# Token-shift stage: the order of the 32-row products in groups 1 to 3

## The chip, the cores and the metric

The kernel runs on one core of a Trainium2 chip. The metric is the device time of one execution in microseconds (us). All data are float32.

## The reference, cut to what matters

The program is one layer: a mixture of 8 experts on x, an attention-like block of the RWKV kind on its result, a second mixture of 16 experts. The change lies in the first part of the attention block, the token shift, whose x is the mixture's result (1024 tokens by 256 channels, for two sequences):

```python
xshift = jnp.pad(x, ((0, 0), (1, 0), (0, 0)))[:, :t]
xx = xshift - x
xxx = x + xx * time_maa_x
m = jnp.tanh(xxx @ time_maa_w1).reshape(b, t, 4, LORA_MIX)     # LORA_MIX = 32
m = jnp.einsum('btfl,flc->fbtc', m, time_maa_w2)
mw, mk, mv, mr = (m[0], m[1], m[2], m[3])
xw = x + xx * (time_maa_w + mw)
xk = x + xx * (time_maa_k + mk)
xv = x + xx * (time_maa_v + mv)
xr = x + xx * (time_maa_r + mr)
r = (xr @ W_r).reshape(b, t, H, HEAD)
k = (xk @ W_k).reshape(b, t, H, HEAD)
v = (xv @ W_v).reshape(b, t, H, HEAD)
ww = time_decay + jnp.tanh(xw @ time_decay_w1) @ time_decay_w2
```

Each of the four tensors mw, mk, mv, mr is a product over only 32 values: those are the 32-row products. A recurrence over time follows, then the second mixture.

## The kernel before

The program is a row of stages with a common end between some of them: the first mixture (to about 225 us), `mix_and_project`, which holds the token shift (to about 335 us), the recurrence (to about 595 us), the second mixture and the final sum.

`mix_and_project` goes over the 1024 time steps in NI = 4 groups (0 to 3) of 256 steps; with two sequences that is 512 columns, one PSUM bank. Channels lie on partitions, in KC = 2 halves of 128. TensorE (PE) works through a list of jobs. Each job fills one bank of a ring of six (`pw0` to `pw5`): job n takes bank n % 6, and must wait until job n - 6 has been read out of it (`taken_by`, line 738). PE never leaves this order. The jobs, with i the group:

- `turn` (two, one for each sequence): transposes the rows that VectorE has summed (`res`). ScalarE (ACT) copies them to `qT`.
- `mix`: the 128 low-rank columns. ScalarE applies tanh, into `mix`.
- `shift`, f, c: the 32-row product of tensor f (0 w, 1 k, 2 v, 3 r), half c of the channels. Its weights and its data lie on partitions 32f to 32f + 31, and it works on those 32 rows of the array alone (line 816, `tile_position`). VectorE takes it: one SCALAR_TENSOR_TENSOR (line 962), and after both halves of a tensor one add (line 968). The semaphore `moved` counts these takings, `shifted_ready` the finished tensors.
- `r`, `k`, `low`, `v`, `dec`: the projections of the shifted tensors. `r` and `k` go out through ScalarE, `v` through VectorE, `low` through a tanh on ScalarE into `dlow`, `dec` (which needs `dlow`) through an exp.

VectorE takes the tensors in the order SHIFT_ORDER = (3, 1, 0, 2), both halves of each, in every group. Its own program for group i is: sums for `turn` of group i + 1, the eight takings and four adds, the differences for group i + 1 (which need both `turn`s to be in `qT`), then `v` and the bounded rates of group i - 1. In PE's list the jobs of group i stand as `mix` i, `r` and `k` of group i - 1, the eight `shift` of group i, `turn` of group i + 1, `low`, `v`, `dec` of group i - 1. Group 0 has an order of its own, and the list for i = 1 has no `r` and `k`, as they went ahead. Group 3 has no `turn` behind it.

Of the kernel before, what the change touches and what calls it, by code (L numbers as in the profile page):

```python
# [17 lines left out]
KC = D // P  # L18
# [667 lines left out]
def mix_and_project(nc, d, t):  # L686


    NI = 4
# [4 lines left out]
    SHIFT_ORDER = (3, 1, 0, 2)  # L694
# [3 lines left out]
    with ExitStack() as ctx:  # L698
# [29 lines left out]
        jobs = [("turn", 0, b) for b in range(B)]  # L728
# [3 lines left out]
        for i in range(1, NI + 1):  # L732
            jobs += [("mix", i)] if i < NI else []
            jobs += pair("r", i - 1) + pair("k", i - 1) if i > 1 else []
            jobs += [("shift", i, f, c) for f in SHIFT_ORDER for c in range(KC)] if i < NI else []
            jobs += pair("turn", i + 1) if i + 1 < NI else []
            jobs += [("low", i - 1), ("v", i - 1, 0), ("v", i - 1, 1), ("dec", i - 1, 0), ("dec", i - 1, 1)] if i else []
        number = {job: n for n, job in enumerate(jobs)}
# [1109 lines left out]
def program(nc, d, out):  # L1848
    with ExitStack() as ctx:
# [50 lines left out]
        with ExitStack() as wkv_ctx:  # L1900
            chunked = [P, SEQ // CH, KC, B, CH]
            r_all, k_all = (wkv_ctx.enter_context(nc.sbuf_tensor(n, chunked, F32)) for n in ("r_all", "k_all"))
            t["r_all"], t["k_all"] = r_all[:], k_all[:]
            t["rate"] = wkv_ctx.enter_context(nc.sbuf_tensor("rate", [P, NT, D], F32))
            t["v_all"] = t["acc"][:].rearrange("p (j b) c -> p j b c", b=B)
            with nc.sbuf_tensor("qT", [P, KC, B, 1 + SEQ], F32) as qT:
                t["qT"] = qT
                mix_and_project(nc, d, t)
            own["h_stored"] = [sem(f"h_stored{i}") for i in range(HL)]
            t["cw"] = {n: wkv_ctx.enter_context(nc.sbuf_tensor("cw_" + n, shape, F32)) for n, shape in (  # L1910
                ("wr", [P, KC, E2]), ("br", [P, E2]),
                ("cond_col", [P, KC, B]), ("bp_col", [P, KC]))}
            t["cw"]["loads_in"] = sem("cw_loads_in")
            wkv_sync, wkv_tensor, wkv_scalar, wkv_gpsimd, wkv_vector = recurrence(nc, d, t, wkv_ctx)
# [86 lines left out]
```

## Time and profile before

| | us |
|---|---|
| time, median of 3 runs | 983.87 |
| lowest and highest | 981.31, 987.32 |
| the profiled execution's own time | 980.73 |
| its span | 979.1 |
| PE busy | 844.3 |
| VectorE busy | 402.1 |
| token-shift stage, its part of the span | about 230 to 335 |

The rows further down come from one profiled execution. A row of the timeline gives the start and the length in us, the engine, the line of the kernel, the operation, output and inputs by name (bank and buffer numbers left out), the shapes, and how many instructions are merged in the row. In brackets stands how long the engine was idle ahead of the row and what ended that. A float32 product is two matmul instructions. Matmuls are pipelined, so the length of a row has the tail of its last one in it.

### The profile page before, as it was taken

The numbers are of one execution on the slowest core, as the hardware profiler recorded it, in microseconds if no ns is written. First come the engines' busy times: TensorE is split into PE (matmuls) and PEld (weight loads), VectorE is DVE, ScalarE is ACT, GpSimd is POOL, SyncE is SP. The second block draws the span as 40 slices with busy tenths as digits, with TensorE's granted clock in tenths as the row PEclk, the third lists the DMA queues.
The fourth block names the chain that finished last, engine by engine and source line by source line (L and its number), as shares of the span: only waits on it lengthen the run. The fifth ranks groups of instructions, "written<-read, shape, count | busy, mean of one in ns | idle before, by whom it ended". The sixth has DMA issues, their size and how long they took to land.

```text
span 979.1 us, 15043 instructions
## 1 busy us (share of the span) xinstructions
PE 844.3 (86%) x4805; PEld 678.2 (69%) x4805; DVE 402.1 (41%) x1191; ACT 301.4 (31%) x803; POOL 254.0 (26%) x478
## 2 busy tenths in 40 slices
PE   5999389956899988999998753999999999999990
PEld 3655279842445456777777643999999999999990
DVE  0364124326875457778778853011111111111115
ACT  1111022211221375666654341223323223323220
POOL 1037712237300201222223201123222222222220
PEclk9999779996889999999999955899999999999995
DMA  7534069964100200000000006899999999999937
GB/s 265 182 124 172 27 218 355 350 217 134 54 1 1 61 5 1 6 12 6 12 12 12 17 16 216 327 350 333 352 341 334 340 338 343 347 342 345 341 139 263
DMA packets 74978, 178.94 MB, mean 183 GB/s; under 512 B 17731, under 2 KB 44694, under 8 KB 62774
## 3 DMA queue, kind: packets, MB, share of 16 engines
q1 hardware_dynamic: 61542, 148.91, 42.4%
q0 software_dynamic: 9456, 25.83, 7.6%
q10 hardware_dynamic: 3936, 3.68, 1.3%
q8 instruction: 20, 0.33, 0.1%
q14 instruction: 24, 0.20, 0.1%
HBM read 153.61 MB, written 24.77 MB: 182 GB/s over the span
## 4 chain that ended last, share of the span: by engine, by line
PE 41%; DVE 8%; DMA 6%; ACT 4%; issue 3%; POOL 2%; SPq 1%; DVEq 0%; POOLq 0%; ACTq 0%
PE b_yp L513 15%; PE b_hp L504 14%; DMA b_xr<-tokens,b_token 4%; PE wkv_pm L1159 3%; PE wkv_pa L1181 2%; DVE wkv_A L1570 2%; ACT wkv_rp L1379 1%; ACT wkv_yn L1417 1%; PE wkv_pz L1196 1%; PE b_tp L493 1%; DMA b_bb<-in_b 1%; DMA both<-picked 1%; PE wkv_pf L1218 1%; DVE wkv_state L1585 1%; DMA cw_br<-in_br 1%
## 5 line engine op out<-in xcount | busy, mean ns | idle before, releaser
L504 PEld LDWEIGHTS b_hp<-b_xT,b_wa 128*128 128x128 f32 x1504 | 180.1, 197 | 6.9 <-issue 3.7
L504 PE MATMUL b_hp<-b_xT,b_wa 128*128 128x128 f32 x1504 | 180.8, 280 | 3.8 <-DMA b_bb<-in_b 3.2
L543 ACT ACTIVATE b_hT<-b_hp,b_ba 128x128 f32<-128x128 f32 x376 | 102.3, 383 | 250.7 <-PE b_hp L504 250.7
L513 PE MATMUL b_yp<-b_wb,b_hT 128*128 128x256 f32 x752 | 169.9, 379 | 0.0
L513 PEld LDWEIGHTS b_yp<-b_wb,b_hT 128*128 128x128 f32 x752 | 139.3, 190 | 17.0
L604 POOL DMA_INDIRECT picked<-b_yo,b_dest x47 | 46.9, 997 | 254.9 <-DVE b_token L573 229.3
L554 DVE COPY b_xT<-b_tp 128x256 f32<-128x256 f32 x47 | 20.0, 425 | 166.5 <-PE b_tp L493 166.5
L563 DVE TENSOR_TENSOR b_yo<-b_yp,b_bb 128x256 f32<-128x256 f32 x47 | 20.0, 425 | 146.7 <-PE b_yp L513 146.7
L1159 PE MATMUL wkv_pm<-span,rate 128*128 128x512 f32 x128 | 63.3, 625 | 3.8 <-ACT wkv_right L1361 2.0
L1570 DVE COPY_PREDICATED wkv_A<-pick,wkv_pa 128x256 f32<-128x256 int32 x80 | 44.1, 552 | 41.0 <-PE wkv_pa L1181 38.9
L610 POOL DMA_INDIRECT b_xr<-tokens,b_token x47 | 45.4, 966 | 43.8 <-DVE b_token L573 29.7
L1498 POOL TENSOR_TENSOR wkv_newton<-wkv_seed 128x4 f32<-128x4 f32 x48 | 11.5, 239 | 158.8 <-DVE wkv_seed L1621 156.3
L1181 PEld LDWEIGHTS wkv_pa<-wkv_rp,wkv_kq 128*128 128x128 f32 x384 | 46.4, 192 | 5.8 <-issue 5.7
L119 POOL DMA_INDIRECT rows<-x_tok,a_row x32 | 31.4, 980 | 66.2 <-DVEq L338 56.8
L1181 PE MATMUL wkv_pa<-wkv_rp,wkv_kq 128*128 128x128 f32 x384 | 48.2, 275 | 0.0
L504 PEld LDWEIGHTS a_hp<-a_xT,a_wa 128*128 128x128 f32 x312 | 41.6, 200 | 8.9 <-issue 3.8
L504 PE MATMUL a_hp<-a_xT,a_wa 128*128 128x128 f32 x312 | 44.2, 287 | 3.0 <-DMA a_wb<-in_W2e 1.7
L513 PE MATMUL a_yp<-a_wb,a_hT 128*128 128x256 f32 x156 | 40.8, 386 | 0.0
L1159 PEld LDWEIGHTS wkv_pm<-span,rate 128*128 128x128 f32 x128 | 22.6, 197 | 25.4 <-issue 15.9
L597 POOL DMA_DIRECT2D outs<-a_yo x39 | 21.2, 544 | 71.4 <-DVE a_yo L561 71.4
L902 POOL DMA_INDIRECT gb<-outs,a_row x32 | 32.5, 1015 | 22.1 <-DVE res L926 11.7
L554 DVE COPY a_xT<-a_tp 128x256 f32<-128x256 f32 x39 | 16.6, 425 | 50.3 <-PE a_tp L493 50.3
(287 smaller groups left out, 1252.7 us busy)
## 6 DMA issues: line engine op xcount, KB each, us to landing
b_wa<-in_W SPq DMA_DIRECT2D x47, 1024.0 KB
b_wb<-in_W SPq DMA_DIRECT2D x47, 1024.0 KB
a_wa<-in_W1e SPq DMA_DIRECT2D x39, 256.0 KB, 3.6
a_wb<-in_W2e SPq DMA_DIRECT2D x39, 256.0 KB, 4.5
b_bb<-in_b SPq DMA_DIRECT2D x47, 128.0 KB
rows<-zero SPq DMA_DIRECT2D x1, 4992.0 KB, 28.6
a_xr<-rows SPq DMA_DIRECT2D x39, 128.0 KB, 4.1
outs<-a_yo POOLq DMA_DIRECT2D x39, 128.0 KB, 3.9
```

The costliest lines, as they stand in the source:

```text
L119: pool.indirect_dma_start(d["rows1"], bass.IndirectOffsetOnAxis(t["a_row"][:, k, tt:tt + 1], 0), t["x_tok"][:, tt, :], None).then_inc(rows ...
L504: last = nc.tensor.matmul(hp[b % 2][:, c // 4, c % 4, :], wa[b][:, k, c * P:(c + 1) * P], xT[b][:, k, :], start=(k == 0), stop=(k == KC - 1))
L513: last = nc.tensor.matmul(yp[b % 2][:, 0:D], hT[b][:, c, :], wb[b][:, c, :], start=(c == 0), stop=(c == C - 1))
L543: last = nc.scalar.activation(hT[b][:, c, :], hp[b % 2][:, c // 4, c % 4, :], ACT.Relu, bias=ba[b][:, c:c + 1])
L554: nc.vector.tensor_copy(xT[b][:].rearrange("p k n -> p (k n)"), tp[0][:, 0:D]).then_inc(xT_ready, 1)
L597: pool.dma_start(outs[bass.ds(s, 1), :, :].rearrange("s p c -> (s p) c"), yo[b][:]).then_inc(stored[b], 16)
L604: pool.indirect_dma_start(outs, bass.IndirectOffsetOnAxis(dest[b][:, 0:1], 0), yo[b][:], None).then_inc(stored[b], 16)
L610: pool.indirect_dma_start(xr[b][:], None, d["tokens2"], bass.IndirectOffsetOnAxis(token[b][:, 0:1], 0)).then_inc(rows_in[b], 16)
L902: pool.indirect_dma_start(gb[q][:, k, :], None, d["outs1"], bass.IndirectOffsetOnAxis(t["a_row"][:, k, tile:tile + 1], 0)).then_inc(got[q] ...
L1159: nc.tensor.matmul(pm[s % 2][:], rate[:, B * c + b, kk * P:(kk + 1) * P], span[:, side, :], start=True, stop=True).then_inc(masks_done, 1)
L1181: last = nc.tensor.matmul(pa[u % 2][:, place_l, c * CH:(c + 1) * CH], keys, rp[par][:, l, c * B + b].rearrange("p h n -> p (h n)"), start= ...
L1570: ins = nc.vector.copy_predicated(A[b][:].rearrange("p h (n s m) -> p h n s m", s=2, m=m)[:, :, :, 1, :], pick[:, l, :].bitcast(I32).rearr ...
```

## The change

One line of PE's list. The eight `shift` jobs of groups 1, 2 and 3 stood tensor by tensor (3 first half, 3 second half, 1 first half, and so on). Now the first halves of 3, 1, 0, 2 come first and then the second halves in the same order. Group 0 keeps its order, and so does everything that VectorE, ScalarE and the other engines do. What PE waits for ahead of a job follows from the list: a job waits for the one six places ahead of it, which is now another one.

```diff
         for i in range(1, NI + 1):
             jobs += [("mix", i)] if i < NI else []
             jobs += pair("r", i - 1) + pair("k", i - 1) if i > 1 else []
-            jobs += [("shift", i, f, c) for f in SHIFT_ORDER for c in range(KC)] if i < NI else []
+            jobs += [("shift", i, f, c) for c in range(KC) for f in SHIFT_ORDER] if i < NI else []
             jobs += pair("turn", i + 1) if i + 1 < NI else []
```

PE's program for group 2, from the sixth shift product on, reads the same before and after, since a row shows the bank and not the tensor. `pw4` and `pw5` are the banks of the two `turn`s (line 806), and `moved` is the count of VectorE's takings.

```order
L816 MATMUL pw1<-mix0,maa2 128x512 [waits mix_ready,rk_ready]
L816 MATMUL pw2<-mix0,maa2 128x512 [waits mix_ready,moved]
L816 MATMUL pw3<-mix0,maa2 128x512 [waits mix_ready,moved]
L806 MATMUL pw4<-ident,res0 128x128 [waits sum_step,moved]
L806 MATMUL pw4<-ident,res1 128x128 [waits sum_step]
L806 MATMUL pw5<-ident,res2 128x128 [waits sum_step,moved]
L806 MATMUL pw5<-ident,res3 128x128 [waits sum_step]
L829 MATMUL pw0<-shifted10,dw1 64x512 [waits shifted_ready,moved]
L835 MATMUL pw1<-wv,shifted12 128x256 [waits shifted_ready,moved]
```

The value of `moved` that each of these rows waits for is what moves, with the taking that reads its bank. VectorE's takings of group 2 (`shifted03` is tensor 3, `shifted01` tensor 1, `shifted00` tensor 0, `shifted02` tensor 2), before and after:

```order
-L962 SCALAR_TENSOR_TENSOR shifted03<-pw3,vec,xx0 128x512
+L962 SCALAR_TENSOR_TENSOR shifted03<-pw0,vec,xx0 128x512
 L968 TENSOR_TENSOR shifted03<-shifted03,qT 128x1024
-L962 SCALAR_TENSOR_TENSOR shifted01<-pw4,vec,xx0 128x512
-L962 SCALAR_TENSOR_TENSOR shifted01<-pw5,vec,xx0 128x512
+L962 SCALAR_TENSOR_TENSOR shifted01<-pw3,vec,xx0 128x512
+L962 SCALAR_TENSOR_TENSOR shifted01<-pw1,vec,xx0 128x512
 L968 TENSOR_TENSOR shifted01<-shifted01,qT 128x1024
-L962 SCALAR_TENSOR_TENSOR shifted00<-pw0,vec,xx0 128x512
-L962 SCALAR_TENSOR_TENSOR shifted00<-pw1,vec,xx0 128x512
+L962 SCALAR_TENSOR_TENSOR shifted00<-pw4,vec,xx0 128x512
+L962 SCALAR_TENSOR_TENSOR shifted00<-pw2,vec,xx0 128x512
```

`pw4`, the bank of the first `turn`, was read by the third taking and is now read by the fifth; `pw5`, read by the fourth before, is now read by the seventh, the first of tensor 2, which stands behind these rows. Group 1 is the same with `pw2` and `pw3`.

In group 3 no `turn` stands behind the shift products, and PE's next banks are `pw0` for `low` and `pw1` for the first `v`. VectorE's takings there (`shifted13` and so on, the same tensors in the other buffer):

```order
-L962 SCALAR_TENSOR_TENSOR shifted11<-pw0,vec,xx1 128x512
-L962 SCALAR_TENSOR_TENSOR shifted11<-pw1,vec,xx1 128x512
+L962 SCALAR_TENSOR_TENSOR shifted11<-pw5,vec,xx1 128x512
+L962 SCALAR_TENSOR_TENSOR shifted11<-pw3,vec,xx1 128x512
 L968 TENSOR_TENSOR shifted11<-shifted11,qT 128x1024
-L962 SCALAR_TENSOR_TENSOR shifted10<-pw2,vec,xx1 128x512
-L962 SCALAR_TENSOR_TENSOR shifted10<-pw3,vec,xx1 128x512
+L962 SCALAR_TENSOR_TENSOR shifted10<-pw0,vec,xx1 128x512
+L962 SCALAR_TENSOR_TENSOR shifted10<-pw4,vec,xx1 128x512
 L968 TENSOR_TENSOR shifted10<-shifted10,qT 128x1024
-L962 SCALAR_TENSOR_TENSOR shifted12<-pw4,vec,xx1 128x512
+L962 SCALAR_TENSOR_TENSOR shifted12<-pw1,vec,xx1 128x512
```

`pw0` moved from the third taking to the fifth, `pw1` from the fourth to the seventh.

## Rows read from the trace of the kernel before

**Rows 1.** The page: the span, and busy time by engine.
```profile
span 979.1 us, 15043 instructions
...
PE 844.3 (86%) x4805; PEld 678.2 (69%) x4805; DVE 402.1 (41%) x1191; ACT 301.4 (31%) x803; POOL 254.0 (26%) x478
```

**Rows 2.** The view of waits, 250 to 335 us: total, times, longest (us).
```profile
DVE shifted L962 <- PE pw L816: 16.2, 3, 8.6
```

**Rows 3.** The timeline of PE, groups 1 to 3.
```profile
261.32 1.97 PE L806 MATMUL pw<-ident,res 128*128 128x128 f32 x8
263.90 3.35 PE L829 MATMUL pw<-shifted,dw 128*64 128x512 f32 x4 [0.61 <-DVE shifted L962]
...
281.14 3.94 PE L816 MATMUL pw<-mix,maa 32*128 32x512 f32 x16
285.89 1.32 PE L806 MATMUL pw<-ident,res 128*128 128x128 f32 x8 [0.80 <-DVE shifted L962]
288.47 3.68 PE L829 MATMUL pw<-shifted,dw 128*64 128x512 f32 x4 [1.26 <-DVE shifted L962]
292.07 4.70 PE L835 MATMUL pw<-wv,shifted 128*128 128x256 f32 x16
...
307.02 3.94 PE L816 MATMUL pw<-mix,maa 32*128 32x512 f32 x16
311.76 1.93 PE L829 MATMUL pw<-shifted,dw 128*64 128x512 f32 x4 [0.80 <-DVE shifted L962]
313.62 3.72 PE L835 MATMUL pw<-wv,shifted 128*128 128x256 f32 x16
...
331.29 1.89 PE L841 MATMUL pw<-dw,dlow 65*128 65x256 f32 x8
```

**Rows 4.** The timeline of VectorE, the takings and adds of groups 1 to 3.
```profile
263.10 1.40 DVE L962 SCALAR_TENSOR_TENSOR shifted<-pw,vec,xx 128x512 f32<-128x512 f32 x2
...
265.68 1.40 DVE L962 SCALAR_TENSOR_TENSOR shifted<-pw,vec,xx 128x512 f32<-128x512 f32 x2
...
268.26 1.22 DVE L931 TENSOR_TENSOR xx<-qT 128x1024 f32<-128x1024 f32 x1
...
282.30 1.61 DVE L962 SCALAR_TENSOR_TENSOR shifted<-pw,vec,xx 128x512 f32<-128x512 f32 x2 [4.92 <-PE pw L816]
...
287.67 1.40 DVE L962 SCALAR_TENSOR_TENSOR shifted<-pw,vec,xx 128x512 f32<-128x512 f32 x2
...
290.25 1.40 DVE L962 SCALAR_TENSOR_TENSOR shifted<-pw,vec,xx 128x512 f32<-128x512 f32 x2
...
308.18 1.61 DVE L962 SCALAR_TENSOR_TENSOR shifted<-pw,vec,xx 128x512 f32<-128x512 f32 x2 [8.58 <-PE pw L816]
...
313.55 1.41 DVE L962 SCALAR_TENSOR_TENSOR shifted<-pw,vec,xx 128x512 f32<-128x512 f32 x2
...
316.13 1.40 DVE L962 SCALAR_TENSOR_TENSOR shifted<-pw,vec,xx 128x512 f32<-128x512 f32 x2
```

**Rows 5.** The tile view of `shifted`: durations in ns (least, median, most).
```profile
L962 DVE SCALAR_TENSOR_TENSOR shifted<-pw,vec,xx x32: 740/745/751, 237.8 to 316.8; 128x512 f32<-128x512 f32 x32
```

**Rows 6.** The timeline of ScalarE, the copy behind group 1's first `turn`.
```profile
262.47 0.60 ACT L851 ACTIVATE qT<-pw 128x512 f32<-128x512 f32 x1 [7.61 <-PE pw L806]
```

**Rows 7.** Stretches: length, busy us of PE, PEld, DVE, ACT, POOL, granted clock, DMA.
```profile
260.00:266.80 6.80, 6.19 (x14) 2.31 (x12) 6.73 (x9) 1.20 (x2) 5.37 (x5) 0.50 0.30 93
287.30:294.10 6.80, 5.63 (x9) 2.41 (x10) 6.70 (x9) 1.13 (x2) 0.00 (x0) 0.50 0.00 0
311.70:335.00 23.30, 21.77 (x73) 13.21 (x74) 11.09 (x17) 5.96 (x10) 0.39 (x2) 1.00 0.00 1
```

**Rows 8.** The timeline of PE where the next stage begins.
```profile
334.65 9.00 PE L1159 MATMUL wkv_pm<-span,rate 128*128 128x512 f32 x16 [1.47 <-PEq L698]
```

**Rows 9.** Stretches of L816 alone: length, PE, PEld, granted clock, DMA.
```profile
281.10:283.10 2.00, 1.96 (x12) 0.91 (x12) 1.00 0.00 0
236.30:238.30 2.00, 1.98 (x4) 0.66 (x4) 1.00 0.22 72
```

## The prediction

> **What bounds the kernel now.** The page comes first. TensorE (PE) is busy for 844.3 us of a span of 979.1 us, 86% [rows 1]. That share is an average over stages with different limits, and the change touches one stage only, the token-shift stage, about 230 to 335 us into the span. So I went to that stage. The view of waits, cut to it, says who holds whom there: VectorE (DVE) stood still for 16.2 us in three waits for L816, the 32-row shift products, once for 8.6 us [rows 2]. That reads as if the shift products were slow. The timeline says otherwise. From the start of `low` in group 2 at 288.47 us PE runs `low`, `v`, `dec`, `mix`, `r`, `k` and the shift products of group 3 up to 307.02 us without a gap worth naming, and in group 3 it runs from `v` at 313.62 us to the last `dec` at 331.29 us, whose end closes the stage [rows 3]. So there is a chain that crosses engines once per group: the shift products start; DVE needs one after the other of them (its part is 10 us long: 282.30 to the end of the row at 290.25 plus the add behind it [rows 4]); PE must wait for DVE before it may overwrite a bank; and from `low` on PE alone is the path to the next group. The next stage starts for every engine behind a common end of this one: PE's first row there stands at 334.65 us and ended a wait for its own block start [rows 8]. What makes `low` late makes the end late.
>
> **What the change does to the path.** No instruction is added or removed: 8 products in each of 3 groups stand in another order in PE's program, and six banks go round. Before, the product six jobs ahead of the first `turn` was the first half of tensor 1, which DVE takes third; now it is the first half of tensor 0, which it takes fifth. For the second `turn` it was DVE's fourth and is now its seventh. In the rows of the order this is the bank that DVE reads: `pw4` and `pw5` of group 2 move from third and fourth place to fifth and seventh. `low` itself waited for the fifth; its own bank is now free earlier, but it is queued behind the second `turn`.
>
> Group 1. DVE's seventh taking begins with the row at 265.68 us, and one such operation lasts 745 ns [rows 4, 5], so the second `turn` may start at 266.43 us, about 266.48 with the 0.05 us that lie between such an end and PE's start (the fifth ends at 263.10 + 0.745 = 263.84, `low` starts at 263.90 [rows 3, 4]). One `turn` is half of the row at 261.32 us, whose eight matmuls last 1.97 us with the tail of the last, about 0.86 us at the clock of that place. `low` then starts at about 267.34 us in place of 263.90: **3.4 us later**.
>
> Group 2. The seventh taking begins at 290.25 us and ends at 290.99; `turn` at 291.05, and `low` at 291.9 in place of 288.47 us [rows 3, 4]: **3.4 us later** (3.0 if PE has its full clock there).
>
> Group 3 has no `turn`. `low` waited for DVE's third taking and now waits for its fifth: 313.55 + 0.745, so 314.35 us in place of 311.76. `v` waited for the fourth and now waits for the seventh: 316.13 + 0.745, so 316.93 us in place of 313.62 [rows 3, 4]. `low` fits between them at full clock (1.93 us). **3.3 us later.**
>
> Together 10.1 us. What stands behind the waiting PE, and who waits for it: the second `turn` feeds ScalarE (ACT), which copies its columns, and DVE forms the next differences from them. ACT's copy began 1.15 us after PE's first `turn` and lasts 0.60 us [rows 3, 6]. With `turn` at 266.48 us the copy ends at 268.23, and DVE's differences stood at 268.26 us [rows 4]: just in time. If that cover were gone it would cost a few tenths on DVE, which has 4.9 us (group 2) and 8.6 us to spare before the next shift products. The other end of the reordering costs nothing: the second half of tensor 3 is now fifth, but it uses the same 32 rows as the first half and lay behind it anyway; the last product waits for DVE's third taking instead of its second (0.7 us later), and DVE wants it some 5 us after that. ScalarE's table load, the gathers on GpSimd and the transfers of the next stage do not change place.
>
> **The clock.** In the stretch 260.0 to 266.8 us the granted clock was 0.50, and again in 287.3 to 294.1 us; in 311.7 to 335 us it was 1.00 [rows 7]. These are the two levels of 1.2 and 2.4 GHz; each half stretch came after PE had stood in gaps around few 32-row products and `turn`s. What it costs is in the rows: `low` lasts 1.93 us at full clock (311.76), 3.68 us at half (288.47) and 3.35 us in group 1; `v` 3.72 us and, partly at half, 4.70 us [rows 3]. So group 2 loses 1.75 + 0.98 = 2.7 us to it now, group 1 1.4 us, group 3 nothing. After the change PE's gaps are longer in all three. Groups 1 and 2 are throttled already, and the throttled stretch now covers more waiting and less work or the reverse; between 0 and 2.7 us each, I take 1.4 for group 1 (no change) and the mean of both, 2.1, for group 2 (0.6 less than now). In group 3 the seventh product waits for DVE's first taking (308.18 + 0.745) and is over at about 309.9 us; between it and `low` at 314.35 PE has the eighth alone: a gap like those of groups 1 and 2, so I expect a half-clock stretch there that was not there. Nothing if it doesn't come; if it does, `low` at 3.6 us ends 1.0 us behind the release of `v`, and `v` loses 0 to 3.6 us. I take 2.0 in all, near the loss of group 2. The clock's sum is 0 - 0.6 + 2.0 = **1.4 us**, bounds -4.9 (no loss anywhere, and `turn` 0.4 us shorter twice) and +5.9 (group 1 like group 2, +1.3; group 3 +4.6).
>
> Sum: 10.1 + 1.4 = 11.5 us. The profiled execution took 980.73 us, and would take 992.2; the median of the three runs, 983.87 us, lies 3.1 us above it, and with the same 11.5 us it becomes **995.4 us**.
>
> **What packing could give.** Products on different row groups can run side by side. A pair of products on the same 32 rows (group 0) takes 1.98 us for its four matmul instructions. In group 2 PE started twelve instructions, six products, in the 2.0 us from 281.10, although they stand in the program as pairs on the same rows [rows 9]. So three row groups already run side by side, each with its two halves behind each other, and the rest of the 3.94 us is waiting for DVE. DVE begins right behind the first product in either order and is never held by the later ones. I cost the gain at nothing.
> The Trainium skill, page "TensorE: Matmul & The Clock Gate", Part 3 ("The mechanism"), holds that matmuls keep program order in start and end; by that rule the old order would make a chain of five steps and the new one two, and that result is the second rival below. Its section "Measured speedup vs the span model" gives 3.07 times for four 32-row tiles, which speaks against my forecast. The trace disagrees with the order rule here: six products in 2.0 us can't be had from pairs that wait for each other.
>
> **Rivals.**
> 1. The delay is hidden: PE's work from `low` on waits somewhere for DVE or ACT anyway, so 3.4 us disappear in each group. Not slower, 984 us. It decides if some wait of that length stands behind `low`. The rows show PE without such a gap from 288.47 to 307.02 and from 313.62 to the end [rows 3], so 8%. Half of it (only group 3, which has nothing behind it but PE's own work, counts: 3.3 us and some clock) gives 988 us, 10%.
> 2. Strict order on PE: the old block is five steps of about 0.99 us (half of 1.98), the new one two, so 2.9 us per group, 8.9 us in all, if the block's end and not DVE sets what follows: 975 us. Against it stand the six products in 2.0 us and PE's waits, which end with DVE's row [rows 3, 9]: 4%.
> 3. The clock takes more: a half-clock stretch falls on `low` and all of `v` in groups 1 and 3, +5.9 instead of +1.4: 1000 us. For it: both groups with gaps of this kind were throttled [rows 7]. 14%.
>
> **How the numbers follow.** Forecast 64%, with a range of its own of 992 to 998 us. The bounds above give 989 (10.1 - 4.9) to 1000 us (10.1 + 5.9). Leaving out the second rival, the fully hidden case and a little of both tails leaves about 2 in 10: 988 to 1001 us. A difference of over 1% is about what a measurement of this kernel can tell from no change, so the line to slower is 993.7 us, close under my forecast. Of the 64% I put 45 above it, all 14 of the clock case and 1 of the rest: slower 60%. Faster is the second rival alone, 4%. The rest, 36%, is within 1%.
>
> **What the profile of the changed kernel would show.** PE's `low` rows stand 3.4 us later behind the shift products in groups 1 and 2; PE's waits for DVE of some 1.7 us ahead of the second `turn` and ahead of `low` of group 3 are new; DVE's row of twelve takings and adds keeps its 10 us. The stage's end moves from 334.65 us to about 346, and everything behind it by the same. The granted clock of the first 10 us behind group 3's shift products falls below 1.00. I am wrong if `low` is late but the next shift products are not, if the shift block gets clearly shorter and DVE starts earlier, or if group 3 keeps its clock and the stage moves by less than 10 us.

## The result and the profile after

| | before | changed |
|---|---|---|
| median, us (6 runs each) | 988.27 | 998.86 |
| lowest and highest | 981.31, 990.06 | 994.85, 1004.15 |
| the profiled execution's span | 979.1 | 1000.8 |

The recorded ratio is 1.0142, 95% interval 1.0109 to 1.0175: the kernel became slower by about 1.4%. It is not the quotient of the two medians, which gives 1.0107 (10.6 us). In a second comparison, further down, the ratio was 1.0117 (1.0089 to 1.0144). The forecast was 11.5 us on 983.87, 1.17%; both intervals hold it. The median of 998.86 us lies 3.5 us above the forecast of 995.4. That is 0.9 us above the range that the forecast itself had, 992 to 998 us, and inside the wide one of 988 to 1001 us.

The page's span and busy time of the changed kernel, which answer to [rows 1]:

```profile
span 1000.8 us, 15043 instructions
...
PE 856.1 (86%) x4805; PEld 682.9 (68%) x4805; DVE 402.9 (40%) x1191; ACT 301.3 (30%) x803; POOL 252.4 (25%) x478
```

The same number of instructions, and the busy time of VectorE and ScalarE is within 1 us of before; PE's is 11.8 us longer. The view of waits of the changed kernel, 262 to 353 us (total, times, longest):

```profile
DVE shifted L962 <- PE pw L816: 13.5, 2, 8.6
...
PE pw L816 <- DVE shifted L962: 6.4, 4, 1.7
...
PE pw L806 <- DVE shifted L962: 4.9, 4, 1.5
...
PE pw L829 <- DVE shifted L962: 1.5, 1, 1.5
```

The same view of the kernel before, 250 to 335 us, has for the shift products:

```profile
PE pw L816 <- DVE shifted L962: 1.3, 1, 1.3
```

VectorE still waits for the shift products, 8.6 us at most, as in [rows 2]. What grew is PE's side: it waits for VectorE 12.8 us in nine waits, four of them ahead of `turn`s (L806) and four ahead of shift products. Before there were five such waits of 4.8 us together: this one, and the four in [rows 3], ahead of one `turn` row and of each `low`.

The timeline of PE, changed kernel. It answers to [rows 3] and [rows 8]:

```profile
261.99 2.08 PE L816 MATMUL pw<-mix,maa 32*128 32x512 f32 x12 [0.78 <-ACT mix L857]
...
270.89 1.12 PE L806 MATMUL pw<-ident,res 128*128 128x128 f32 x4 [0.51 <-DVE shifted L962]
273.47 1.12 PE L806 MATMUL pw<-ident,res 128*128 128x128 f32 x4 [1.46 <-DVE shifted L962]
274.51 3.67 PE L829 MATMUL pw<-shifted,dw 128*64 128x512 f32 x4
...
292.16 3.08 PE L816 MATMUL pw<-mix,maa 32*128 32x512 f32 x14
...
299.49 1.12 PE L806 MATMUL pw<-ident,res 128*128 128x128 f32 x4 [1.46 <-DVE shifted L962]
302.07 1.12 PE L806 MATMUL pw<-ident,res 128*128 128x128 f32 x4 [1.46 <-DVE shifted L962]
303.11 3.16 PE L829 MATMUL pw<-shifted,dw 128*64 128x512 f32 x4
...
320.17 3.08 PE L816 MATMUL pw<-mix,maa 32*128 32x512 f32 x14
...
327.49 3.67 PE L829 MATMUL pw<-shifted,dw 128*64 128x512 f32 x4 [1.46 <-DVE shifted L962]
331.10 4.61 PE L835 MATMUL pw<-wv,shifted 128*128 128x256 f32 x16
...
353.00 8.99 PE L1159 MATMUL wkv_pm<-span,rate 128*128 128x512 f32 x16 [1.46 <-PEq L698]
```

The eight transposes of the two `turn`s stood in one row behind the shift products. Now they are two rows, 2.58 us apart, and `low` (L829) comes behind the second. The timeline of VectorE, which answers to [rows 4], has what they wait for:

```profile
272.67 1.40 DVE L962 SCALAR_TENSOR_TENSOR shifted<-pw,vec,xx 128x512 f32<-128x512 f32 x2
274.11 1.23 DVE L968 TENSOR_TENSOR shifted<-shifted,qT 128x1024 f32<-128x1024 f32 x1
275.25 1.23 DVE L931 TENSOR_TENSOR xx<-qT 128x1024 f32<-128x1024 f32 x1
...
301.27 1.40 DVE L962 SCALAR_TENSOR_TENSOR shifted<-pw,vec,xx 128x512 f32<-128x512 f32 x2
...
321.33 1.61 DVE L962 SCALAR_TENSOR_TENSOR shifted<-pw,vec,xx 128x512 f32<-128x512 f32 x2 [8.58 <-PE pw L816]
...
326.69 1.41 DVE L962 SCALAR_TENSOR_TENSOR shifted<-pw,vec,xx 128x512 f32<-128x512 f32 x2
```

The seventh taking of group 1 begins at 272.67 us, ends 0.745 us later [rows 5], and PE starts the second `turn` at 273.47. In group 2: 301.27 and 302.07. In group 3 the fifth taking begins at 326.69 and `low` starts at 327.49. VectorE itself loses nothing: its differences at 275.25 us stand right behind the add.

Granted clock of the changed kernel in four stretches (columns as in [rows 7]): one in group 0, then one in each group behind the shift products.

```profile
241.70:251.20 9.50, 9.50 (x12) 3.63 (x12) 6.10 (x7) 1.20 (x2) 4.27 (x5) 0.51 0.27 81
268.10:278.10 10.00, 7.82 (x14) 2.67 (x14) 9.69 (x12) 1.20 (x2) 4.26 (x5) 0.50 0.22 66
298.80:305.50 6.70, 4.55 (x11) 2.18 (x12) 6.60 (x8) 1.20 (x2) 0.00 (x0) 0.50 0.00 0
326.10:332.80 6.70, 5.31 (x8) 2.18 (x9) 5.77 (x7) 0.59 (x1) 0.00 (x0) 0.50 0.00 0
```

The last one is new: before, PE had its full clock (1.00) behind the shift products of group 3 [rows 7]. The first one lies in code that the change does not touch.

**Where the 21.7 us between the two spans are.** From the timelines of PE I take three points: the first shift product of group 1, the first row of the next stage, and the end. The first point of the kernel before:

```profile
255.00 2.45 PE L816 MATMUL pw<-mix,maa 32*128 32x512 f32 x12 [0.78 <-ACT mix L857]
```

Ahead of it: 261.99 - 255.00 = 7.0 us more. The stage: 353.00 - 261.99 = 91.0 against 334.65 - 255.00 = 79.65, 11.4 us more. Behind it: 647.8 against 644.5, 3.3 us more. So half of the difference is outside of what changed, and needed an explanation of its own.

### The profile page after: what moved, and what is told of

Same layout as the page of the kernel before. It is cut to its first block, busy times and chain, and to the rows that moved or that the text cites. A ratio compares the mean times of both kernels' runs of the same rounds, so it can differ in the third digit from the quotient of the medians.

```text
span 1000.8 us, 15043 instructions
## 1 busy us (share of the span) xinstructions
PE 856.1 (86%) x4805; PEld 682.9 (68%) x4805; DVE 402.9 (40%) x1191; ACT 301.3 (30%) x803; POOL 252.4 (25%) x478
## 3 DMA queue, kind: packets, MB, share of 16 engines
q10 hardware_dynamic: 3936, 3.68, 1.2%
## 4 chain that ended last, share of the span: by engine, by line
PE 39%; DVE 8%; DMA 8%; ACT 4%; issue 4%; POOL 2%; SPq 0%; DVEq 0%; POOLq 0%; ACTq 0%
PE b_yp L513 14%; PE b_hp L504 12%; DMA b_xr<-tokens,b_token 6%; PE wkv_pm L1159 4%; PE wkv_pa L1181 2%; DVE wkv_A L1570 2%; ACT wkv_rp L1379 1%; PE wkv_pz L1196 1%; PE b_tp L493 1%; ACT wkv_yn L1417 1%; DMA b_bb<-in_b 1%; DMA both<-picked 1%; PE wkv_pf L1218 1%; DVE wkv_state L1585 1%; DVE wkv_left L1691 1%
## 5 line engine op out<-in xcount | busy, mean ns | idle before, releaser
L1498 POOL TENSOR_TENSOR wkv_newton<-wkv_seed 128x4 f32<-128x4 f32 x48 | 11.4, 238 | 160.4 <-DVE wkv_seed L1621 157.9
```

## The experiments

Two theories had to be told apart. A: the banks. PE waits for VectorE's fifth and seventh taking, and the lower clock adds to it. B: the packed order is itself slower, or hands VectorE its operands late. Two side questions: how much of the loss is the clock, and what the 7.0 and 3.3 us outside are. In each comparison the kernel before ran on the same chip.

Each ratio comes from several executions, each stage time from one profiled execution. All stage times below are read as above, from the first shift product of group 1 (start) to the next stage's first row:

| kernel | start | next stage | stage, us | ratio to before, 95% interval |
|---|---|---|---|---|
| before | 255.00 | 334.65 | 79.65 | |
| f2_before (again) | 260.80 | 339.53 | 78.7 | 0.9996 (0.9972 to 1.0020) |
| changed | 261.99 | 353.00 | 91.0 | 1.0142 (1.0109 to 1.0175) |
| f1_after (again) | 260.37 | 351.24 | 90.9 | 1.0117 (1.0089 to 1.0144) |
| e1_match | 263.42 | 339.54 | 76.1 | 0.9978 (0.9954 to 1.0002) |
| e2_adds_last | 260.15 | 333.96 | 73.8 | 0.9974 (0.9955 to 0.9993) |
| e3_group3 | 260.39 | 344.34 | 84.0 | 1.0071 (1.0041 to 1.0101) |
| e4_warm | 259.06 | 345.06 | 86.0 | 1.0108 (1.0083 to 1.0134) |
| f3_diff_first | 262.39 | 334.02 | 71.6 | 0.9948 (0.9914 to 0.9982) |
| f4_banks7 | 260.76 | 347.40 | 86.6 | 1.0059 (1.0035 to 1.0082) |

### e1_match: VectorE follows the packed order

PE's order is the changed one. VectorE takes in that order too.

```diff
-    for n, f in enumerate(SHIFT_ORDER):
-        for c in range(KC):
-            take(f, c)
-        add(f)
+    for f in SHIFT_ORDER:          # groups 1 to 3
+        take(f, 0)
+    for f in SHIFT_ORDER:
+        take(f, 1)
+        add(f)
```

(and the counts that PE waits for, to match)

> The changed order on TensorE stays, and VectorE takes the products of groups 1 to 3 in that same order (first halves of 3, 1, 0, 2, then each second half with its add behind it), so that banks come free in the order in which TensorE wants them back. Theory A (the banks: the slow-down is TensorE waiting for VectorE's fifth and seventh taking before the two turns and before low and v): the turns now wait for the third and fourth taking, which come 2.1 and 2.8 us into VectorE's row, so low starts about 4.6 us behind the shift products in group 2 instead of 10.95 us, then mix waits for the differences; all the loss goes and some 7 us below the kernel before: about 0.985 to 0.995 of before. Theory B (four row groups side by side are slower, or hand VectorE its operands late): the order on TensorE is the changed one, so the time stays 10 us or more above before, ratio 1.01 or more.

Measured: 0.9978 (0.9954 to 1.0002). The packed order is in this kernel, and the loss is gone: theory B falls. The timeline of PE in group 2 (line numbers are 1 higher in this kernel):

```profile
288.24 3.74 PE L817 MATMUL pw<-mix,maa 32*128 32x512 f32 x16
...
292.94 1.93 PE L830 MATMUL pw<-shifted,dw 128*64 128x512 f32 x4
...
298.60 2.00 PE L842 MATMUL pw<-dw,dlow 65*128 65x256 f32 x8
302.54 2.49 PE L812 MATMUL pw<-xxx,maa 128*128 128x512 f32 x4 [1.94 <-DVE xxx L938]
```

`low` starts 292.94 - 288.24 = 4.7 us behind the first shift product in group 2 (expected 4.6; changed kernel 10.95). The gain over the kernel before was expected at 0.5 to 1.5%. It is 0.2%, and the interval reaches to no gain at all: the expectation missed. Part of the reason is in the rows: `mix` began 3.9 us behind the start of `dec`, after a wait for VectorE's differences.

### e2_adds_last: the old order on PE, the adds behind the takings

```diff
     for f in SHIFT_ORDER:
         for c in range(KC):
             take(f, c)
-        add(f)
+    for f in SHIFT_ORDER:          # groups 1 to 3
+        add(f)
```

> The kernel before with its old order on TensorE; VectorE in groups 1 to 3 does the eight takings first and the four adds behind them. The banks come free at the same moments as in e1_match, with the old order of products. Theory A: as e1_match within 2 us, 0.985 to 0.995 of before, since packing by four brings nothing over the old order. If packing by four brings something by itself (rival of strict order on TensorE), e1_match is faster than this one by 5 us or more.

Measured: 0.9974 (0.9955 to 0.9993), and e1_match 0.9978. The expected 0.985 to 0.995 missed here too; that the two kernels agree within 2 us held: the medians are 982.08 and 982.13 us. With the banks coming free at the same moments, the packed order and the old one give the same time: packing brings nothing here that can be measured in the whole. The rows of L816 agree. The changed kernel's L816 alone, in the first 2.0 us of group 2's shift products, against [rows 9]:

```profile
292.10:294.10 2.00, 1.94 (x12) 0.87 (x12) 1.00 0.00 0
```

Twelve instructions in either order. The timeline of PE in e2_adds_last:

```profile
284.46 3.94 PE L816 MATMUL pw<-mix,maa 32*128 32x512 f32 x16
288.34 1.10 PE L806 MATMUL pw<-ident,res 128*128 128x128 f32 x8
289.37 1.93 PE L829 MATMUL pw<-shifted,dw 128*64 128x512 f32 x4
...
294.79 1.89 PE L841 MATMUL pw<-dw,dlow 65*128 65x256 f32 x8
298.45 1.96 PE L811 MATMUL pw<-xxx,maa 128*128 128x512 f32 x4 [1.77 <-DVE xxx L937]
```

No wait from the shift products to `dec`, and `low` and `v` have their full-clock durations in this group. Then `mix` waits for the differences, as in e1_match.

The stages of the two differ more than the medians. The packed order has `low` of group 2 0.2 us earlier behind the first shift product (4.70 against 4.91 us), yet e1_match's stage is 2.3 us longer. In its trace `r` behind the late `mix` lasts 4.81 us instead of 3.60; the granted clock was 0.75 from 302.6 to 309.5 us. And the stage of e2_adds_last is 5.4 us shorter than before's mean, while its median is only 1.8 us lower: behind the stage its trace took 646.8 us, where those of e1_match and f2_before took 640.2 and 641.4. With one trace of each I can't say whether that is chance.

### e3_group3: the changed order in group 3 alone

```diff
-    [("shift", i, f, c) for c in range(KC) for f in SHIFT_ORDER]
+    [("shift", i, f, c) for c in range(KC) for f in SHIFT_ORDER] if i == NI - 1 else
+    [("shift", i, f, c) for f in SHIFT_ORDER for c in range(KC)]
```

> The changed order in group 3 alone; groups 1 and 2 as in the kernel before. Theory A: low starts 7.3 us behind the shift products as in the changed kernel instead of 4.7, and v 3.3 us later than before; with a half-clock stretch on low and v 5 to 6 us in all, ratio 1.005 to 1.006. Theory B and the clock-alone theory give no number for one group that differs from a third of the whole, 1.004 to 1.005, and the trace tells them apart by where TensorE waits.

Measured: 1.0071 (1.0041 to 1.0101), whose lower part holds the expected 1.005 to 1.006. It also holds the 1.004 to 1.005 of the other theories, so the trace has to decide. The stage is 84.0 us, 4.8 above the mean of the two traces of before (79.2); group 3 alone, from its first shift product to the next stage, took 344.34 - 311.45 = 32.9 us against 27.6. The timeline of PE, and one stretch with its clock:

```profile
318.77 3.68 PE L830 MATMUL pw<-shifted,dw 128*64 128x512 f32 x4 [1.46 <-DVE shifted L963]
322.37 4.67 PE L836 MATMUL pw<-wv,shifted 128*128 128x256 f32 x16
```

```profile
317.50:324.20 6.70, 5.43 (x8) 2.26 (x9) 5.64 (x7) 0.59 (x1) 0.00 (x0) 0.50 0.00 0
```

`low` starts 318.77 - 311.45 = 7.3 us behind the first shift product, runs at half clock (3.68 against 1.93 us), and `v` starts 3.6 us behind it. Group 3 alone gives its own two terms: the wait, and a half-clock stretch that the old order does not have there.

### e4_warm: the changed kernel with work in the gaps

Eight products that nobody reads are added in groups 1 to 3, each ahead of one of PE's waits for VectorE: ahead of the last shift product of each group, of each `turn` behind it and, in group 3, of `low`. (`fillers` stands for the list of these jobs.)

```diff
+    if i and job in fillers:
+        nc.tensor.matmul(pv[:], wk[:, 0, 0:P], wr[:].rearrange("p k n -> p (k n)"), start=True, stop=True)
     if n >= BANKS:
         pe.wait_ge(*taken_by(jobs[n - BANKS]))
```

> The changed kernel with 8 products added that nobody reads (128 rows, 512 columns, weights already in SBUF, into the spare bank pv), one ahead of each wait of TensorE for VectorE behind the shift products of groups 1 to 3. They lie in the gaps. If the clock has its part in the loss as the prediction has it (low and v at half clock in all three groups of the changed kernel: about 1.7, 1.3 and 2.7 us), the stage gets 4 to 6 us shorter, ratio 1.008 to 1.010 of before. If the waits alone make the loss, nothing changes, or it gets 1 us slower: 1.014 to 1.015.

Measured: 1.0108 (1.0083 to 1.0134), just above the expected 1.008 to 1.010, and the stage 86.0 us against 91.0. PE does more and the stage gets 5 us shorter. That the whole kernel gets faster by it is not shown, as the ratios (1.0108 against 1.0142 or 1.0117) have intervals that overlap; the traces show it of the stage. The timeline of PE in group 3 (line numbers are 3 higher in this kernel; L800 is the added product):

```profile
319.93 1.13 PE L800 MATMUL pv<-wr,wk 128*128 128x512 f32 x2
321.46 1.93 PE L832 MATMUL pw<-shifted,dw 128*64 128x512 f32 x4 [0.40 <-DVE shifted L965]
324.04 3.72 PE L838 MATMUL pw<-wv,shifted 128*128 128x256 f32 x16 [0.65 <-DVE shifted L965]
```

`low` is still late, 321.46 - 314.13 = 7.3 us behind the first shift product, so the wait stays. But it lasts 1.93 us and `v` 3.72 us, the full-clock durations of [rows 3]. In group 2 `low` started 10.5 us behind the first shift product instead of 10.95, for the `turn` ahead of it was at full clock and held PE for 0.58 us instead of 1.04.

### f1_after and f2_before: both kernels again

> The changed kernel again, on this chip and beside the others, for a second trace. The stage from the first shift product of group 1 to the next stage took 91.0 us in its first trace and 79.6 us in the trace before; the rest of the difference of 21.7 us between the two spans (7.0 us ahead of it and 3.4 us behind) is not in code that changed. If it is chance of one execution, the stage shows 89 to 92 us again and the parts outside it move by several us either way; ratio 1.012 to 1.015.

> The kernel before again, for a second trace and as a measure of what this comparison can tell: ratio 1.000 within 0.003. If the 7.0 us ahead of the changed place were chance, group 0 (from its first turn to the first shift product of group 1) takes 38 to 42 us here as in the traces of the other kernels, not the 34.4 us of the first trace of before.

Measured: 1.0117 (1.0089 to 1.0144), a little below what was expected, and 0.9996. The changed kernel's stage is 90.9 us again, before's 78.7. The parts outside moved: ahead of the stage 260.4 us (changed) and 260.8 (before), so the 7.0 us are gone. Behind the stage it is 994.8 - 351.2 = 643.5 us and 980.9 - 339.5 = 641.4, where the first traces had 647.8 and 644.5: this part moves by 3 us from one execution to the next too, and over the ten traces of this document it lies between 640.2 and 647.8 us. Of the 7.0 us, 2.0 stood ahead of group 0's first shift product, which starts at 236.31 us in the first trace of before and at 238.31 in the changed kernel's (237.12 in f2_before). From there to group 1's first one is 18.7 us in the first trace of before, and 23.7 in the other two. What these 5.0 us were is in the granted clock in group 0, first in the first trace of before, then in the second:

```profile
236.30:254.90 18.60, 17.91 (x44) 7.06 (x44) 14.75 (x19) 4.07 (x7) 6.93 (x8) 1.00 0.19 58
```

```profile
239.50:249.70 10.20, 10.20 (x17) 4.22 (x16) 7.20 (x9) 1.79 (x3) 5.10 (x6) 0.50 0.30 87
```

The trace on which I had worked had its full clock through group 0. In the other nine traces PE runs part of that stretch at half clock (0.50 for at least 5 us).

### f3_diff_first: the wait that remained

As in e2_adds_last all eight takings come first. VectorE now forms the next differences right behind them, and `v` and the rates stand between the adds.

```diff
     takings of group i
+    differences(i + 1)             # groups 1 and 2
+    add(3), add(1)
+    values(i - 1), bounded_rates(i - 1)
+    add(0), add(2)
-    add(3), add(1), add(0), add(2)
-    differences(i + 1)
-    values(i - 1), bounded_rates(i - 1)
```

> As e2_adds_last, and VectorE forms the differences of the next group right behind the eight takings, then two adds, then v and the rates, then the other two adds. In the trace of e2_adds_last mix of group 3 waited for those differences (it began 3.66 us behind dec, against 1.73 us in the kernel before). If that wait is what bounds the stage there, groups 1 and 2 get 1 to 2 us shorter each, the stage about 70 us, ratio 0.993 to 0.996. If VectorE's order is not the bound, nothing against e2_adds_last: 0.997.

Measured: 0.9948 (0.9914 to 0.9982), as expected, and faster than both kernels: 979.43 us against 983.72. The stage is 71.6 us, the shortest of all. That the whole is faster than e2_adds_last is not shown, as their intervals overlap. The timeline of VectorE and of PE in group 2:

```profile
287.69 5.56 DVE L961 SCALAR_TENSOR_TENSOR shifted<-pw,vec,xx 128x512 f32<-128x512 f32 x8 [2.64 <-PE pw L816]
293.17 1.22 DVE L931 TENSOR_TENSOR xx<-qT 128x1024 f32<-128x1024 f32 x1
```

```profile
296.85 1.89 PE L841 MATMUL pw<-dw,dlow 65*128 65x256 f32 x8
298.58 1.88 PE L811 MATMUL pw<-xxx,maa 128*128 128x512 f32 x4
```

`mix` now starts 1.73 us behind the start of `dec`, without a wait, where e2_adds_last took 3.66.

### f4_banks7: one more bank

```diff
-    BANKS = 6
+    BANKS = 7
```

> The changed kernel with seven banks in the ring instead of six, so each job waits for the one seven places ahead. Theory A gives each wait by count: in groups 1 and 2 the first turn needs VectorE's third taking, the second its fifth, and low itself its seventh, so low still starts about 10 us behind the shift products (9.9 against 10.9 in the changed kernel); in group 3 low needs the third (4.7 us as in the kernel before), v the fifth and the seventh. Together 3 to 5 us back of the loss, ratio 1.009 to 1.011. If the number of free banks in itself were the matter (the ring too short for the packed order), a seventh bank would take away most of the loss: 1.003 or less.

Measured: 1.0059 (1.0035 to 1.0082), less than theory A had given (1.009 to 1.011) and above the 1.003 of the other reading. The stage is 86.6 us, 4.3 less than in the changed kernel. The waits came out as counted. The timeline of PE:

```profile
297.80 1.11 PE L806 MATMUL pw<-ident,res 128*128 128x128 f32 x4 [1.92 <-DVE shifted L962]
300.38 3.67 PE L829 MATMUL pw<-shifted,dw 128*64 128x512 f32 x4 [1.47 <-DVE shifted L962]
...
322.94 1.93 PE L829 MATMUL pw<-shifted,dw 128*64 128x512 f32 x4 [1.66 <-DVE shifted L962]
325.52 1.99 PE L835 MATMUL pw<-wv,shifted 128*128 128x256 f32 x8 [0.65 <-DVE shifted L962]
328.10 1.99 PE L835 MATMUL pw<-wv,shifted 128*128 128x256 f32 x8 [0.58 <-DVE shifted L962]
```

`low` of group 2 starts 300.38 - 290.47 = 9.9 us behind the first shift product and now has a wait of its own, for the seventh taking. In group 3 `low` is back at 4.7 us, and each half of `v` waits. The places are as theory A says; the ratio is lower than the stage explains (7.4 us over before would be 1.0075, still inside the interval), and I leave that open.

## Why the prediction was right or wrong

**The path.** Right. The late `low` went through PE's chain to the next shift products and to the end of the stage. The first rival (hidden delay) is out: nothing was hidden, and VectorE waited for the next shift products as long as before (8.58 us).

**The waits for banks.** Right in place and nearly in size. Group by group, the way from the first shift product to `low`:

| group | before | changed | more | forecast |
|---|---|---|---|---|
| 1 | 8.90 | 12.52 | 3.6 | 3.4 |
| 2 | 7.33 | 10.95 | 3.6 | 3.4 |
| 3 | 4.74 | 7.32 | 2.6 (`v` 4.3) | 2.6 (`v` 3.3, and 1.0 from the clock) |

The 0.2 us twice are a term that I mis-sized: I took a `turn` as half of a row of two, 0.86 us. Standing alone at half clock it holds PE for 1.04 us (273.47 to 274.51, the start of `low`).

One more size was wrong, and cost nothing. The eighth shift product was to start 0.7 us later, since it waits for VectorE's third taking instead of the second. But an add of 1.23 us lies between those two. In group 2 it starts 4.75 us behind the first shift product (296.91 - 292.16), where it was 2.93 us in the kernel before. VectorE takes it last, 5.0 us after that start.

**The clock.** Right in the sum, with luck in the single groups. From `low` to the next shift products group 1 took 17.65 us (17.57 in the second trace) against 17.24 and 17.69 before: no change to speak of, as forecast. Group 2 took 17.05 us against 18.55 and 17.18, 0.8 less on average; forecast 0.6 less. That was the middle between two bounds, and the two traces of before differ by 1.4 us among themselves, so the agreement is luck. Group 3 from the first shift product to the next stage: 32.8 us against 27.6, 5.2 more; forecast 3.3 + 2.0. The sum of the stage was 11.5 us, and measured are 91.0 - 79.2 = 11.8 us over two traces each. e4_warm takes 5.0 us off; the forecast had 1.4 + 2.1 + 2.0 = 5.5 us of clock loss in the changed kernel, of which 1.4 us net were new.

The third rival had the half clock on `low` and all of `v` in groups 1 and 3, and 1000 us. The measured 998.86 us lies nearer to that than to the forecast, but not by this cause: `v` took 3.80 us in group 1 and 4.61 in group 3, against 3.72 at full clock, and the stage grew by 11.8 us, not by 16.

**Packing.** Right: no gain that shows in the whole. The second rival, strict order on PE, would have made e1_match faster than e2_adds_last by 5 us or more, and their medians are equal. The Trainium skill, "TensorE: Matmul & The Clock Gate", Part 3 ("The mechanism"), says that matmuls keep program order in start and end. Here matmuls of three row groups ran side by side, twelve instructions in 2.0 us [rows 9], though the program has them in pairs on the same rows; the trace does not agree.

**What failed** is the level on which the 11.5 us were put: the term "the median of the three runs, 983.87 us", and with it the forecast's own range of 992 to 998 us. That range put nothing to a shift of this base. With three more executions the median of the kernel before was 988.27 us, 4.4 us higher, while in the two later comparisons it was 983.92 and 983.72. On 988.27 us the same 11.5 us give 999.8, 0.9 us above the measured 998.86. On 983.72 us they give 995.2, and f1_after had 996.44. Why the three later executions of before stood near 990 us (989.21 to 990.06) stays open, as none of them has a trace. Against 988.27 us the 995.4 would be only 0.7% more, so the difference is what can be judged. It was forecast at 11.5 us, and measured at 14.0 and 11.5 us by the ratios, 10.6 and 12.7 by the medians.

The step from the trace to the profiled execution failed too: "The profiled execution took 980.73 us, and would take 992.2", and the stage's end "from 334.65 us to about 346". The execution took 1002.42 us and the end came at 353.0 (351.24 in the second trace). I took one profiled execution for a typical one. It had its full clock through group 0, which none of the nine others had, and was 5.8 us ahead of its own repetition by the first shift product of group 1 (255.00 against 260.80), 5.0 of them gained in group 0.

The chance of 60% for slower by over 1% was cautious: the line stood 1.7 us under the forecast, and in the second comparison the interval still reaches below 1%.

## What to carry to other kernels

In a ring of banks, the order in which the producer fills is also the order in which it wants them back: list for each job the consumer's step that frees its bank, for the old order and the new, and the later step is the price. A gain from packing counts only if the consumer waits for the later products; here it began behind the first in either order. When an order has to change, change the consumer's with it (e1_match: the loss was gone). And let the consumer free banks before it does its other work: with the old order on PE that was worth 0.3% (e2_adds_last), and 0.5% with the differences moved ahead as well (f3_diff_first).

## What the runs showed of the hardware that was not expected

- 32-row products on three row groups ran side by side even where the program has them in pairs on the same rows: twelve instructions in 2.0 us, where one pair alone (four instructions) takes 1.98 us. The packed order put no more into its first 2.0 us, twelve as well.
- Work that computes nothing can shorten a stage: eight added products kept TensorE at its full clock (1.00 over `low` and `v` of group 3, where it had been 0.50 over `low` and the beginning of `v`), and the stage went from 91.0 to 86.0 us. For the whole kernel no gain is shown.
- Code that did not change moved by 5.8 us between two executions of the same program. 5.0 of them lie in group 0, with the granted clock at 1.00 in one and 0.50 for some 10 us in the other.
